# A slot mark and two record products become one compare-and-multiply per tile and half in the first walk of a graph kernel

**Profile.** One profiled execution on the slowest core, in us unless ns is written; L12 is line 12 of the kernel. 1 busy time (PEld: TensorE's weight loads), 2 busy tenths in 40 slices (PEclk: granted clock), 3 DMA queues, 4 the chain that ended last, 5 costly groups with the idle time before them and its releaser, 6 DMA issues. The chain is left out here.

```text
span 4231.4 us, 113593 instructions
## 1 busy us (share of the span) xinstructions
PE 3339.0 (79%) x30222; PEld 3086.3 (73%) x30222; DVE 3104.4 (73%) x9431; ACT 2820.5 (67%) x6760; POOL 2866.4 (68%) x2930
## 2 busy tenths in 40 slices
PE   6478777777767773588888825886899999999998
PEld 4367666666666662488888724775899999999998
DVE  2777777777777777888888875665677777777776
ACT  3477777777777774466666612443777877777786
POOL 3577777777777773477777710575777777777775
PEclk9688988889888886799999968998999999999999
DMA  5344444444343442477777794675333333333332
GB/s 157 90 115 118 115 118 115 118 114 121 108 109 109 111 111 53 113 197 197 192 199 195 196 268 129 204 224 170 80 74 76 75 74 73 74 73 76 76 73 55
DMA packets 592006, 522.81 MB, mean 124 GB/s; under 512 B 329973, under 2 KB 485697, under 8 KB 591911
## 3 DMA queue, kind: packets, MB, share of 16 engines
q1 hardware_dynamic: 454310, 291.51, 24.8%
q0 software_dynamic: 94192, 195.52, 20.3%
q10 hardware_dynamic: 43409, 34.66, 2.6%
HBM read 343.60 MB, written 177.79 MB: 123 GB/s over the span
## 5 line engine op out<-in xcount | busy, mean ns | idle before, releaser
L896 POOL DMA_INDIRECT w_src_row<-node_table,w_at_src x1021 | 1039.5, 1018 | 318.6 <-issue 274.5
L2530 POOL DMA_INDIRECT edge_room<-h_table,g_at_dst x980 | 937.8, 957 | 312.1 <-issue 268.4
L1663 PE MATMUL w_pw<-w_weighed,w_row_in 128*128 128x224 f32 x3140 | 629.6, 359 | 202.6 <-ACT w_weighed L1630 106.0
L1663 PEld LDWEIGHTS w_pw<-w_weighed,w_row_in 128*128 128x128 f32 x3140 | 592.3, 192 | 239.8 <-DMA w_row_in<-node_table,w_at_late 117.9
L1676 POOL DMA_INDIRECT w_row_in<-node_table,w_at_late x549 | 558.2, 1017 | 215.2 <-issue 149.3
L2661 PE MATMUL g_ps<-edge_room,g_same 128*128 128x129 f32 x3920 | 481.4, 278 | 0.0
L1630 ACT ACTIVATE w_weighed<-w_put,aberr_room 128x56 f32<-128x56 f32 x1570 | 398.4, 329 | 106.8 <-DVE w_put L1594 105.6
L2661 PEld LDWEIGHTS g_ps<-edge_room,g_same 128*128 128x128 f32 x3920 | 454.2, 192 | 0.0
L2761 DVE TENSOR_TENSOR g_pick<-g_sp,g_node_f 128x1024 bf16<-128x1024 f32 x196 | 239.6, 1222 | 260.8 <-PE g_sp L2625 237.7
L2749 DVE TENSOR_SCALAR g_same<-g_iota_f,g_lo,g_record 128x256 f32<-128x256 f32 x1176 | 409.9, 416 | 8.1 <-DVE g_lo L2739 8.1
L2673 PE MATMUL g_ps<-edge_room,g_win_same 128*128 128x129 f32 x3136 | 394.6, 279 | 10.8 <-ACT edge_room L2582 10.8
(11 more groups left out here) (323 smaller groups left out, 7037.1 us busy)
## 6 DMA issues: line engine op xcount, KB each, us to landing
gathered<-w_src_row SPq DMA_DIRECT2D x79, 462.0 KB
w_row_in<-gathered SPq DMA_DIRECT2D x79, 462.0 KB
aggT<-w_total SPq DMA_DIRECT2D x157, 224.0 KB
gathered<-w_src_row SPq DMA_DIRECT2D x78, 396.0 KB
w_row_in<-gathered SPq DMA_DIRECT2D x78, 396.0 KB
aggT<-w_zeros ACTq DMA_DIRECT2D x157, 159.5 KB
a_in<-aggT SPq DMA_DIRECT2D x50, 500.0 KB
a_again<-aggT SPq DMA_DIRECT2D x24, 1024.0 KB, 6.3
```

Source lines behind the costliest of these rows:

```text
L896: pool.indirect_dma_start(src_row[q.h][:, k, :], None, node_table, bass.IndirectOffsetOnAxis(ap=at_src[q.h][:, k:k + 1], axis=0),).then_in ...
L1663: last = nc.tensor.matmul(pw[b % 4][:, :, :], row_in[s][:, b % 2 * TPU + k, 0:F], weighed[b % 4][:, k, :, :], start=(k == 0), stop=(k == T ...
L2530: pool.indirect_dma_start(h_row[r][:, j, 0:F], None, h1_table, bass.IndirectOffsetOnAxis(ap=at_dst[r][:, j:j + 1], axis=0),).then_inc(rows ...
```

**Starting point.**

| what | value |
|---|---|
| time, median of 3 (lowest to highest) | 4217.95 us (4216.07 to 4218.65) |
| span of the profiled execution, first to last instruction | 4231.4 us |
| busy over the whole span | PE 79%, DVE 73%, ACT 67%, POOL 68% |
| DVE busy in 300:700, 700:1100, 1100:1500 us | 301.22, 299.74, 290.04 us |
| POOL busy in the same stretches | 307.18, 307.23, 306.78 us |
| ACT busy in the same stretches | 304.95, 305.51, 294.47 us |
| PE busy in the same stretches | 309.78, 307.32, 290.34 us |

**Computes.**

```python
h = relu(x @ W_ft + b_ft); pos = h[:, :3]
dpos = pos[src] - pos[dst]
dist = norm(dpos); dist_norm = dist / max(dist)
transformed = h[src] @ W_conv + b_conv
for i in range(4):
    aberr = ...                       # from dist_norm, dpos and velocity i
    agg = segment_sum(transformed * aberr, dst)
    ...                               # batch norm, relu, attention
x = layernorm(x + dense(views))
deg = segment_sum(edge_weight, src); deg = where(deg < 0.5, deg + 1, deg)
w = edge_weight / deg[src]
out = segment_sum(w[:, None] * relu(x @ W.T + b)[dst], src)
x = layernorm(x + out)
```

**Modification.**

`rank` no longer makes the one-hot marks `slot_hot` and multiplies them twice over all ten tiles. For each tile and each half of the record, one `tensor_scalar` compares `cell_iota` with the edge's slot number and multiplies the outcome by the edge's value; both are read as one scalar per partition. The chain link between marks and products, its semaphore and the tile `slot_hot` go. The results in `vals` are the same.

```diff
-                slot_hot = tensor(ctx, "w_slot_hot", [P, SPT, CELL])
...
                     def rank(q):
 
                         dve.wait_ge(prefixed, q.n + 1)
-                        chain = Chain(dve, rank_step, q.n)
                         nc.vector.tensor_reduce(slot_no[:, tiles(q)], pf[:, :, :], axis=AX.X,
                                                 op=ALU.max).then_inc(ranked_ready, 1)
                         dve.wait_ge(ranked_ready, q.n + 1)
-                        chain.link(nc.vector.tensor_tensor(
-                            slot_hot[:, :, :],
-                            cell_iota[:, :].unsqueeze(1).to_broadcast([P, SPT, CELL]),
-                            slot_no[:, tiles(q)].unsqueeze(2).to_broadcast([P, SPT, CELL]), ALU.is_equal))
                         after(dve, recorded, q.n - 1)
-                        for w in range(2):
-                            last = nc.vector.tensor_tensor(
-                                vals[q.h][:, w, :, :], slot_hot[:, :, :],
-                                pair[:, w, tiles(q)].unsqueeze(2).to_broadcast([P, SPT, CELL]),
-                                ALU.mult)
+                        for t in range(SPT):
+                            at = q.chunk * SPT + t
+                            for w in range(2):
+                                last = nc.vector.tensor_scalar(
+                                    vals[q.h][:, w, t, :], cell_iota[:, :],
+                                    slot_no[:, bass.ds(at, 1)], pair[:, w, bass.ds(at, 1)],
+                                    ALU.is_equal, ALU.mult)
                         last.then_inc(vals_ready, 1)
```

More of the change, by code:

```diff
@@ L760, in resnorm_gnn @@
                  picked, grid_picked, masked_ready, measured, measure_step, hot_ready, hot_cast,
-                 prefixed, ranked_ready, rank_step, vals_ready, recorded, taken, cell_ready,
+                 prefixed, ranked_ready, vals_ready, recorded, taken, cell_ready,
                  run_ready, end_step, place_found) = (
@@ L767, in resnorm_gnn @@
                         "masked_ready", "measured", "measure_step", "hot_ready", "hot_cast", "prefixed",
-                        "ranked_ready", "rank_step", "vals_ready", "recorded", "taken",
+                        "ranked_ready", "vals_ready", "recorded", "taken",
                         "cell_ready", "run_ready", "end_step", "place_found"))
```

**Predicted.** VectorE was to become the first walk's bound, 10.9 us a span against GpSimd's 9.45: about 1.4 us over 157 spans, +220 us, taken as +210 us after short gaps close. Predicted 4430 us, between 4345 and 4495 us.

**Effect.** The edit cost 2.2% of the run time.

| | before | changed |
|---|---|---|
| time, median (lowest to highest), 4 executions each | 4218.3 us (4216.07 to 4220.77) | 4314.48 us (4311.77 to 4317.45) |
| ratio, 95% interval | | 1.0225 (1.0211 to 1.024) |
| span of the profiled execution | 4231.4 us | 4311.7 us |

The changed kernel is 96 us slower. The forecast was 4430 us, between 4345 and 4495 us: the direction held, the size did not, and the time lies outside the range.

A forecast was written before the change was run, and what follows sets the result against it.

The forecast's parts named there:

- GpSimd sets the pace of the walk before: First walk: a span takes 9.45 us, set by GpSimd's gathers (837.5 us), their gaps (251.9 us) and scatters; VectorE second.
- The fixed part outweighs the elements: New VectorE instructions in `rank`: fixed 0.28 us each against 0.53 ns an element; VectorE needs 10.9 us a span, above GpSimd's 9.45.
- The twenty instructions take "5.1 to 5.2 us": VectorE, per span: twenty compare-and-multiplies of 56 elements at a pitch of 0.257 us, replacing products and link of 2.25 us.
- VectorE can take up 1.5 us of waiting (its slack) and 0.1 us of short gaps a span: First walk: VectorE occupied 7.9 us a span, slack 1.5 us; gaps before window loads and issue close, perhaps 0.1 us.
- The strongest way to the other side: Large VectorE products lengthen gathers, short forms overlap under 0.16 us: up to 0.25 us a span gained, 4180 us; chance faster 0.07.

**Why the kernel got slower, and where the prediction went wrong.**

**The cause.** The change replaced three VectorE instructions of 560 elements per span by twenty of 56. They took 2.17 us from the first to what follows, and the twenty take 4.39 us, 0.220 us each, although the elements written and read fell. The first walk had room for part of it only. Before, a span took 9.41 us, paced by GpSimd, whose gathers and scatters with the gaps ahead of them filled the stretch from 300 to 1500 us (1201 us), and VectorE waited 1.5 us of a span for TensorE (193.9 us in 127 spans); after, VectorE waits 2.8 us in 120 spans, is busy 92% of the time, and a span takes 9.98 us. 0.57 us x 156 is 89 us of the measured 96 us. The other 7 us are not assigned: the profiled execution of the kernel before spans 4231.4 us, 13 us above its median time of 4218.3 us, so the two traces do not settle single microseconds. With ten of the twenty instructions left out the kernel took 4191.8 us, where the kernel before took 4224.8 us on the same chip: all of the slowdown hangs on these instructions. That it is VectorE's throughput and not the late marks shows in the run with the marks ahead of the twenty instructions: TensorE's 194 us of waits for marks became 68.5 us of waits for the products, and the time stayed at 1.017 of before.

**What sets the 0.22 us.** With half of them cut from 56 to 8 columns an instruction still took 0.196 us; with one scalar given as a constant it took 0.159 us. The pitch of unaltered instructions was 0.22 us. So 0.03 us of it is elements, 0.06 us the second scalar from memory, and the rest is there in any case with one such scalar. The Trainium skill says in "VectorE: DVE Perf Modes", section "The TRN2 errata", that instructions with SBUF sources pay a fixed latency each, and that "many small tiles pay it per-tile"; the 0.196 us of the instructions with 8 columns agree. By its row of 58 cycles plus half the elements at 0.96 GHz an instruction would be 0.09 us, by estimate; the measured 0.22 us decides.

**Point by point.** The forecast's steps were these.

- GpSimd sets the pace of the walk before: held. With ten of the twenty left out, VectorE's part took as long as before (2.2 us), the gathers were 0.25 us a span shorter, and the span shrank by 0.23 us.
- The fixed part outweighs the elements, VectorE becomes the bound, the kernel gets slower: held: VectorE's wait for TensorE fell from 193.9 to 2.8 us, and with 0.6 us less of these instructions per span (one scalar of half of them made constant) the span fell by 0.50 us.
- The twenty instructions take "5.1 to 5.2 us": this failed. They take 4.4 us. The forecast took a pitch of 0.363 us at 256 elements from one run of six instructions that lasted 2.23 us, and came to 0.257 us at 56. That run was not typical. The kernel before has 196 such runs: 104 of 2.02 or 2.03 us, 39 of 2.04 to 2.14 us, and 53 of 2.23 to 2.25 us. Two rows of VectorE's timeline, and two gathers of the second layer on GpSimd's:

```profile
3120.01 2.02 DVE L2749 TENSOR_SCALAR g_same<-g_iota_f,g_lo,g_record 128x256 f32<-128x256 f32 x6
3125.13 2.23 DVE L2749 TENSOR_SCALAR g_same<-g_iota_f,g_lo,g_record 128x256 f32<-128x256 f32 x6
```

```profile
3119.97 0.95 POOL L2530 DMA_INDIRECT edge_room<-h_table,g_at_dst  x1 [0.31 <-issue]
3125.01 0.94 POOL L2530 DMA_INDIRECT edge_room<-h_table,g_at_dst  x1 [0.30 <-DVE g_at_dst L2735]
```

  The longer runs hold one stall each. In every one of the 53 a single pitch is stretched from 0.32 us to between 0.54 and 0.56 us, and the instruction behind it starts 0.03 to 0.04 us after a gather of GpSimd ends; in the 39 the stretched pitch is 0.35 to 0.46 us and the next start 0.03 to 0.05 us after such an end. So the forecast divided a wait for GpSimd's gather into its pitch. (The cause is read from the coincidence; no run took the gathers away.)

  With 2.02 us, a run without a stall, the same sum gives (2.02 - 0.416) / 5 = 0.321 us at 256 elements and 0.321 - 200 x 0.53 ns = 0.215 us at 56, twenty of them 4.3 us: the measured pitch within 3%. The length of one instruction had been read rightly (0.28 us + 56 x 0.53 ns = 0.31 us, and the median of the 3,140 is 304 ns); it was the pitch, how far one overlaps the next, that was off. Added on VectorE were 5.2 - 2.25 = 2.95 us a span by forecast and 2.34 us by the traces: 0.6 us x 157 = 95 us of the miss.
- VectorE can take up 1.5 us of waiting (its slack) and 0.1 us of short gaps a span before the walk gets longer: nearly. Of 2.34 us added, 0.57 us came through, so 1.77 us were taken up, 0.17 us more than thought, worth 27 us.

Together, 210 - 95 - 27 = 88 us, against 96 us measured; the 8 us between them are not explained. The mechanism was right and one term, the time added on VectorE, was a quarter too large (2.95 against 2.34 us); because only what stands above the slack reaches the time, that quarter, with the slack a little larger than thought, more than doubled the answer.

The strongest way to the other side was that the large products lengthen the gathers and that the short forms come at under 0.16 us. The first half is true: gathers fell from 1014 to 969 ns. The second is not, at 0.22 us. But when ten of the twenty were left out, VectorE stayed below GpSimd, the gathers were shorter (975 ns), and the kernel was 33 us faster than before.

**What to carry to other kernels.**

An instruction's price on VectorE was mostly fixed here (0.19 us of 0.22 us at 56 elements and of 0.32 us at 256), and a second scalar read from memory was part of it; count instructions before elements when wide ones are split into narrow ones. When a change pushes an engine through its slack into being the bound, the answer is a small difference of large terms: take the pitch of back-to-back instructions from many runs in the trace, not from one row that may hold a stall, and widen the range by the error of the large term. Wide VectorE products of two tensors also cost something on GpSimd that their own row does not show.

**What the runs showed of the hardware.**

In the first walk a gather of GpSimd that begins while VectorE runs a wide product of two tensors in memory is held until that product is nearly done. Of the 826 gathers of the kernel before from 300 to 1500 us, 176 took over 1.0 us, and each of them began under one of the three products of 560 elements; the 588 that began under no such product and under no marks took at most 0.972 us. In the changed kernel, where the marks (a product of two tensors of 490 bf16 elements) are the only wide one left, every gather over 1.0 us overlaps a mark. The extra time goes by what is left of the product when the gather begins: the 29 gathers over 1.0 us that began under a mark took 0.94 us and what was left of the mark, less 0.117 us, within about 0.01 us. The rows above show it: the gather at 1108.15 us began 0.31 us before the end of the marks (1107.80 + 0.66) and took 1.13 us. In these two kernels no gather that began more than 0.1 us ahead of such a product was lengthened by it (0.977 us at most). On average gathers took 1014 ns before, 969 ns in the changed kernel and 975 ns with ten instructions. The Trainium skill says in "SBUF — State Buffer", section "Who interferes with whom", that a VectorE instruction with two SBUF inputs contends with a GpSimd instruction that reads SBUF; the gathers that began under the 560-element products and the marks agree.

It also says there that a VectorE instruction in a two-port mode, which `tensor_scalar` can enter, and GpSimd lock each other out. Here the fp32 `tensor_scalar` of 56 elements ran at 0.5 ns an element, and the 379 gathers of the changed kernel that began under them, clear of the marks, took 0.952 us on average and at most 0.996 us, so next to nothing of it is to be seen on GpSimd's side. Beside the 256-element ones of the second layer it is small: the 271 gathers that began under one took 0.975 us on average and at most 1.08 us, those that began while VectorE stood idle 0.947 us. On VectorE's side it agrees with the two lengths of the run of six, 2.02 and 2.23 us: the instruction that comes late starts 0.03 to 0.04 us after the end of a gather, in all 53 of the long runs.
